# Attention inside a fused six-stage kernel: wider row maxima, narrower exponentials, another pairing of the products' query tiles

## The edit

Row maxima: a piece covers all keys of 128 queries, up to 1024 columns in a pair of banks (3 and 4, or 5 and 6), and one reduction replaces two and the joining of the two half rows. Exponentials: 512 queries each, with the banks 0, 1 and 2 in turn. Products: one result bank, 7; column group j takes the query tiles j and j + 4. The result is copied out after key tile 1 of the next head instead of 3, and is transposed in four column groups.

```diff
-EVAC_AT = 3
+EVAC_AT = 1
-ST0 = RING * N // P
+ST0 = RING * 2 * N // P
...
 class Pieces:
-        local = [("max", m) for m in range(len(scores))]
+        local = [("max", q) for q in range(NKT)]
         local.insert(out_after, ("out", 0))
         local.insert(turn_after, ("turn", 0))
...
-                    found.append((piece, place, 4 + place % 2))
+                    self.steps[n].append(((kind, q), count, 3 + 2 * (count % 2)))
...
-            self.pieces = Pieces(own, 2, len(own) // 2 + 2)
+            self.pieces = Pieces([(q + 1) * P if self.causal else N for q in range(NKT)], 1, NKT // 2 + 1)
...
+            self.halves_of = [(kt, hf) for kt in range(NKT) for hf in range(2) if width(kt) < (hf + 1) * BLK]
+            self.groups = len(self.halves_of)
+            self.upto = [len([g for g in self.halves_of if g[0] <= kt]) for kt in range(NKT)]
...
 def evacuate(n, slot):
-                nc.scalar.copy(osb[:, slot, :], ps[:, 6 + slot, 0:QW]).then_inc(s.o_evac, 1)
+                nc.scalar.copy(osb[:, slot, :], ps[:, 7, 0:QW]).then_inc(s.o_evac, 1)
...
 def exps(i, r):
-                for kt in range(NKT):
-                    lo = s.first_query(kt)
-                    act.wait_ge(s.st_done, ST0 + n * NKT + kt + 1)
+                for k, (kt, hf) in enumerate(s.halves_of):
+                    g = n * s.groups + k
+                    lo = max(0, s.first_query(kt) - hf * BLK)
+                    act.wait_ge(s.st_done, ST0 + g + 1)
...
-                    st = ps[:, 2 * (kt % 2):2 * (kt % 2) + 2, :].rearrange("p b c -> p (b c)")
-                    nc.scalar.activation(ws[:, kt, lo:N], st[:, lo:N], ACT.Exp, scale=s.scale).then_inc(s.exp_done, 1)
-                    if kt == EVAC_AT and started:
+                    nc.scalar.activation(ws[:, kt, hf * BLK + lo:(hf + 1) * BLK], ps[:, g % 3, lo:BLK], ACT.Exp,
+                                         scale=s.scale).then_inc(s.exp_done, 1)
+                    if k + 1 == s.upto[EVAC_AT] and n:
                         evacuate(n - 1, (r + 1) % 2)
...
+            def head_max(i, r, bank, q):
+                slot, keys = (r + 2) % RING, s.pieces.keys[q]
...
+                for c in range(0, keys, BLK):
+                    w = min(BLK, keys - c)
+                    diag = s.causal and c + w == keys
+                    mm = in_columns(bank + c // BLK, 0, w, qs[0:KM, slot, q * P:(q + 1) * P], ks[0:KM, slot, c:c + w],
+                                    True, not diag)
...
 def turn_max(n, slot, bank):
-                pe.wait_ge(s.row_done, n + 1)
-                return nc.tensor.transpose(ps[0:NKT, bank, 0:P], rowmax[:, slot, 0, :], ident)
+                pe.wait_ge(s.ring_out, s.pieces.last_max[n] + 1)
+                return nc.tensor.transpose(ps[0:NKT, bank, 0:P], rowmax[:, slot, :], ident)
...
 def turn_out(n, slot, bank):
-                    mm = nc.tensor.transpose(ps[:, bank, c * P:(c + 1) * P], osb[:, slot, c * P:(c + 1) * P], ident)
+                    mm = in_columns(bank, c * P, (c + 1) * P, osb[:, slot, c * P:(c + 1) * P], ident, True, True)
...
 def scores(i, r, kt):
-                if type(i) is not int or n or kt >= 2:
-                    pe.wait_ge(s.exp_done, n * NKT + kt - 1)
-                for hf in range(2):
+                for k, (own, hf) in enumerate(s.halves_of):
+                    if own != kt:
+                        continue
+                    g = n * s.groups + k
+                    if g >= 3:
+                        pe.wait_ge(s.exp_done, g - 2)
...
-                mm.then_inc(s.st_done, 1)
+                    mm.then_inc(s.st_done, 1)
...
 def values(i, r, kt):
-                pe.wait_ge(s.exp_done, n * NKT + kt + 1)
+                pe.wait_ge(s.exp_done, n * s.groups + s.upto[kt])
...
-                    pe.wait_ge(s.o_evac, n + 1)
+                    pe.wait_ge(s.o_evac, n + 2)
+                moving = ws[:, kt, :].rearrange("p (c j q) -> p j c q", c=QW // P, q=P)
                 for j in range(N // QW):
-                    lo = max(0, s.first_query(kt) - j * QW)
-                    if lo >= QW:
+                    c0 = len([c for c in range(QW // P) if s.causal and c * (N // QW) + j < kt])
+                    if c0 == QW // P:
                         continue
...
-                    mm = nc.tensor.matmul(ps[VM * j:VM * (j + 1), 6 + r % 2, lo:QW],
-                                          vr[:, slot, kt * VW:kt * VW + VM], ws[:, kt, j * QW + lo:(j + 1) * QW],
+                    mm = nc.tensor.matmul(ps[VM * j:VM * (j + 1), 7, c0 * P:QW],
+                                          vr[:, slot, kt * VW:kt * VW + VM], moving[:, j, c0:, :],
...
-                def reduce(i, r, bank, m):
-                    return v.tensor_reduce(rowmax[:, slot, c // BLK, q:q + 1], ps[:, bank, 0:w], AX.X, ALU.max)
-                def whole_rows(i, r, place):
-                    v.tensor_tensor(rowmax[:, slot, 0, q0:], rowmax[:, slot, 0, q0:], rowmax[:, slot, 1, q0:],
-                                    ALU.max).then_inc(s.row_done, 1)
+                def row_max(i, r, bank, q):
+                    wide = ps[:, bank:bank + 2, :].rearrange("p b c -> p (b c)")[:, 0:s.pieces.keys[q]]
+                    return v.tensor_reduce(rowmax[:, (r + 2) % RING, q:q + 1], wide, AX.X, ALU.max)
```

More of the change, by code:

```diff
@@ L94, with __init__ @@
 class Pieces:
-    def __init__(self, scores, turn_after, out_after):
-        self.scores = scores
-        local = [("max", m) for m in range(len(scores))]
+    def __init__(self, keys, turn_after, out_after):
+        self.keys = keys
+        local = [("max", q) for q in range(NKT)]
         local.insert(out_after, ("out", 0))
@@ L104, in __init__, with step, spread @@
         self.local, self.per = local, len(local)
-        assert self.per % 2 == 0
-        self.before, count = {}, 0
+        self.steps, self.last_max, count = {}, {}, 0
         for n in range(-2, HEADS + 1):
[L108 to L121, removed]
-                    found.append((piece, place, 4 + place % 2))
-                    k += 1
-                else:
[L125 to L133, removed]
+            self.steps[n] = []
+            for kind, q in local:
+                if 0 <= n + {"max": 2, "turn": 1, "out": -1}[kind] < HEADS:
+                    self.steps[n].append(((kind, q), count, 3 + 2 * (count % 2)))
+                    if kind == "max":
+                        self.last_max[n + 2] = count
+                    count += 1
+                else:
+                    self.steps[n].append(None)
+    def step(self, n):
+        return [p for p in self.steps[n] if p]
+    def spread(self, n):
         cuts = [round(k * self.per / (2 * NKT)) for k in range(2 * NKT + 1)]
-        return [[p for p in found[a:b] if p] for a, b in zip(cuts, cuts[1:])]
+        return [[p for p in self.steps[n][a:b] if p] for a, b in zip(cuts, cuts[1:])]
 class Stage:
@@ L203, in __init__ @@
             self.ring_out = new("ring_out")
-            self.row_done = new("row_done")
             self.msplit = new("msplit")
@@ L231, in __init__ @@
         self.first_query = width
+        if not self.kind.startswith("ffn"):
+            self.halves_of = [(kt, hf) for kt in range(NKT) for hf in range(2) if width(kt) < (hf + 1) * BLK]
+            self.groups = len(self.halves_of)
+            self.upto = [len([g for g in self.halves_of if g[0] <= kt]) for kt in range(NKT)]
 def bodies(loop, count, step):
@@ L342, in build @@
         osb = sb("osb", [P, 2, QW])
-        rowmax = sb("rowmax", [P, RING, 2, NKT])
+        rowmax = sb("rowmax", [P, RING, NKT])
         mf = sb("mf", [NKT, 2, P])
@@ L419, in step @@
                 if more:
-                    sp.wait_ge(s.st_done, ST0 + (n + 1) * NKT)
+                    sp.wait_ge(s.st_done, ST0 + (n + 1) * s.groups)
                     load(n + RING, r % RING)
@@ L613, in evacuate @@
                 act.wait_ge(s.nrm_done, n + 1)
-                nc.scalar.copy(osb[:, slot, :], ps[:, 6 + slot, 0:QW]).then_inc(s.o_evac, 1)
+                nc.scalar.copy(osb[:, slot, :], ps[:, 7, 0:QW]).then_inc(s.o_evac, 1)
             def exps(i, r):
                 n = i * ROUND + r
-                started = type(i) is not int or n > 0
-                for kt in range(NKT):
-                    lo = s.first_query(kt)
-                    act.wait_ge(s.st_done, ST0 + n * NKT + kt + 1)
-                    if started:
+                for k, (kt, hf) in enumerate(s.halves_of):
+                    g = n * s.groups + k
+                    lo = max(0, s.first_query(kt) - hf * BLK)
+                    act.wait_ge(s.st_done, ST0 + g + 1)
+                    if n:
                         act.wait_ge(s.pv_done, (n - 1) * NKT + kt + 1)
-                    st = ps[:, 2 * (kt % 2):2 * (kt % 2) + 2, :].rearrange("p b c -> p (b c)")
-                    nc.scalar.activation(ws[:, kt, lo:N], st[:, lo:N], ACT.Exp, scale=s.scale).then_inc(s.exp_done, 1)
-                    if kt == EVAC_AT and started:
```

(58 more changed lines are left out.)

## What the kernel has to compute

```python
# attn0: rotary position embedding on q and k, all keys
scores = einsum('bhnd,bhmd->bhnm', q, k) / sqrt(128)
inter  = einsum('bhnm,bhmd->bhnd', softmax(scores), v)
x = x + (inter @ Wo + bo)
# attn1: low-rank q, k, v; causal
scores = einsum('bqhd,bkhd->bhqk', Q, K) / sqrt(8)
attn   = softmax(where(tril, scores, -inf))
x = x + einsum('bhqk,bkhd->bqhd', attn, V) @ W_o
```

## The kernel as it stood

| what | value |
| --- | --- |
| time before, median of 3 | 2821.78 us (2820.58 to 2823.2) |
| the profiled execution: its time, its span | 2817.16 us, 2815.3 us |
| busy PE, DVE, ACT, POOL | 2186.6 (78%), 1720.5 (61%), 1324.5 (47%), 694.6 (25%) us |
| L1326, row maxima on DVE, x1792 | 1064.1 us busy |
| L627, exponentials on ACT, x1024 | 855.3 us busy |
| L878, products with the values on PE, x6656 | 638.4 us busy |
| 500 to 1250 us (most of attn0): PE, DVE, ACT busy | 732.2, 674.7, 532.7 us of 750 |
| 2000 to 2700 us (attn1 and a part of what follows) | 640.7, 475.5, 370.2 us of 700 |

### One profiled run, no edit

The page is one execution under the profiler, slowest core; times in us unless marked ns, Lnnn a source line. Parts: engine busy times, 40 slices in busy tenths (PEclk is TensorE's granted clock), DMA queues, the critical chain, the costliest instruction groups (busy, mean ns, idle before and its releaser), DMA issues.

```text
span 2815.3 us, 72735 instructions
## 1 busy us (share of the span) xinstructions
PE 2186.6 (78%) x30216; PEld 1373.7 (49%) x30216; DVE 1720.5 (61%) x3840; ACT 1324.5 (47%) x2260; POOL 694.6 (25%) x852
## 2 busy tenths in 40 slices
PE   1787166999999999984884177377999999994773
PEld 1676122444444444443774166324666666663673
DVE  6300676999999999966003920355777777777203
ACT  1433231777777777763432332142555555553321
POOL 0577300000000000001775157400000000000674
PEclk8799676999999999996997579766999999997897
DMA  3455322100000011102555122322111111111224
GB/s 94 133 171 161 82 75 64 31 30 30 30 30 30 31 31 31 31 7 77 181 169 149 45 53 74 99 81 65 40 38 40 39 39 39 39 32 45 56 82 118
DMA packets 150381, 189.43 MB, mean 67 GB/s; under 512 B 38176, under 2 KB 108736, under 8 KB 149952
## 3 DMA queue, kind: packets, MB, share of 16 engines
q1 hardware_dynamic: 131648, 147.33, 17.4%
q0 software_dynamic: 18432, 37.79, 5.1%
HBM read 133.66 MB, written 46.14 MB: 64 GB/s over the span
## 4 chain that ended last, share of the span: by engine, by line
PE 53%; DVE 18%; POOL 14%; issue 7%; DMA 5%; SPq 2%; ACT 1%; POOLq 0%; DVEq 0%; ACTq 0%
PE ps L803 27%; PE ps L878 15%; POOL results L947 7%; POOL work L938 6%; DVE rowmax L1326 4%; PE ps L720 3%; PE ps L732 2%; DMA work<-tokens_in,token_of 2%; PE ps L828 2%; DVE sums L1046 1%; DVE xnT L1169 1%; DVE x L1235 1%; SPq L392 1%; DMA k_parts<-parts 1%; PE ps L822 1%
## 5 line engine op out<-in xcount | busy, mean ns | idle before, releaser
L1326 DVE TENSOR_REDUCE rowmax<-ps 128x1 f32<-128x512 f32 (+3 forms) x1792 | 1064.1, 630 | 176.5 <-PE ps L803 167.1
L627 ACT ACTIVATE work<-ps 128x1024 f32<-128x1024 f32 (+7 forms) x1024 | 855.3, 837 | 533.9 <-PE ps L803 520.3
L803 PE MATMUL ps<-ks,qs 96*32 96x512 bf16 (+3 forms) x7168 | 758.2, 367 | 40.7 <-DMA ks<-k_parts 15.5
L803 PE MATMUL ps<-qs,ks 128*32 128x512 bf16 (+3 forms) x7168 | 642.3, 357 | 0.0
L878 PE MATMUL ps<-work,vr 128*32 128x256 f32 (+1 forms) x6656 | 638.4, 373 | 0.3 <-ACT work L627 0.3
L984 POOL TENSOR_TENSOR mp<-mf,nil 8x128 bf16<-8x128 f32 x128 | 57.4, 448 | 1490.0 <-DVE mf L1341 1490.0
L803 PEld LDWEIGHTS ps<-ks,qs 96*32 96x32 bf16 x7168 | 228.1, 94 | 396.0 <-DVE rowmax L1326 330.6
L938 POOL DMA_INDIRECT work<-tokens_in,token_of x288 | 279.3, 970 | 417.4 <-DVE token_of L1189 330.0
L803 PE MATMUL ps<-cbf 128*32 128x128 bf16 x4096 | 350.2, 221 | 0.0
L947 POOL DMA_INDIRECT results<-work,row_of x288 | 281.2, 976 | 95.2 <-issue 84.1
L803 PEld LDWEIGHTS ps<-qs,ks 128*32 128x32 bf16 x7168 | 258.8, 97 | 83.9 <-ACT work L627 4.0
(11 more groups left out here) (173 smaller groups left out, 1565.6 us busy)
## 6 DMA issues: line engine op xcount, KB each, us to landing
wts<-in_experts SPq DMA_DIRECT2D x80, 578.0 KB, 3.9
qs<-q_parts SPq DMA_DIRECT2D x128, 144.0 KB
ks<-k_parts SPq DMA_DIRECT2D x128, 144.0 KB
work<-results SPq DMA_DIRECT2D x64, 256.0 KB, 5.0
k_parts<-parts SPq DMA_DIRECT2D x80, 128.0 KB, 2.4
tokens_in<-xn SPq DMA_DIRECT2D x8, 1024.0 KB, 5.1
wts<-in_experts SPq DMA_DIRECT2D x16, 512.0 KB, 3.9
q_parts<-parts SPq DMA_DIRECT2D x48, 128.0 KB, 2.4
```

The costliest lines, as they stand in the source:

```text
L627: nc.scalar.activation(ws[:, kt, lo:N], st[:, lo:N], ACT.Exp, scale=s.scale).then_inc(s.exp_done, 1)
L803: mm = nc.tensor.matmul(ps[own, bank, c0:c1], weights[:, own], moving, start=start, stop=stop, skip_group_check=True)
L1326: return v.tensor_reduce(rowmax[:, slot, c // BLK, q:q + 1], ps[:, bank, 0:w], AX.X, ALU.max)
```

## On the chip

New time over old: 0.9727, so faster.

The kernel after takes 2744.79 us (median of 4 runs, 2744.32 to 2745.27) where the kernel before takes 2821.93 us: a ratio of 0.9727, 95% interval 0.9715 to 0.9738, so 77 us less.

The account below looks back on a forecast made before the run. TensorE and VectorE were taken as nearly full in the first attention stage, TensorE as the limit in the causal one. Savings of 45 us and 38 us from 2821.93 us gave 2738 us, range 2695 to 2788 us.

Parts of the forecast that it names:

- The first stage: First of two attention stages, 64 heads: a head takes 11.2 us instead of 11.92, saving 0.7 x 64 = 45 us.
- VectorE's shorter work: First attention stage: eight maxima of 1024 columns take 9.5 us, 0.8 us less a head, and joining two rows goes.
- its floor: First attention stage: TensorE's matmuls, products and two transpositions need about 10.9 us a head, an estimated minimum.
- The estimate of a wide reduction: First attention stage: one maximum over 1024 columns should take 1.23 us, about 1.19 us with the overlap seen.
- the short pieces that break the turn: First attention stage: short pieces interrupt TensorE and VectorE alternating on two single banks, where the extra 1 us arises.
- ScalarE's cost: First attention stage: sixteen exponentials at 597 ns and a 0.37 us copy make 9.9 us a head, under the floor.
- The causal stage: Attention stage with causal mask: forecast gain 0.6 x 64 = 38 us.
- The step that failed: Causal stage: TensorE is the limit; three key tiles need 128 columns where 256 were streamed, saving 0.66 us a head.
- six more matmuls a head: Causal stage: small extra matmuls take back some of the 0.66 us a head; no size given.
- fewer waits for VectorE: Causal stage: fewer waits for VectorE give some time; no size given.
- The strongest rival: Three score banks, 90% full ScalarE, one result bank stall every head: first stage 12.4 us a head, 2850 us; slower 0.08.

## Looking back

### Why the prediction was right in its total and wrong in one of its terms

**The main cause.** The kernel became faster (2821.9 to 2744.8 us) because the row maxima are made in pieces of 1024 columns, each in a pair of banks and reduced by one instruction. With everything of the change but this, the kernel took 2833.0 us, 11.6 more than the kernel before; put in on top of the other parts, the new maxima are worth 88 us. About half of that is the larger piece in its bank pair, with the short pieces in other places (43 us), and half the single reduction, which needs no joining (45 us): with the bank pairs kept and each piece reduced in two halves that are joined, the kernel took 2790.2 us.

**The first stage: right in size, its cause split in two.** The prediction said that VectorE's shorter work lets TensorE near its floor, estimated at 10.9 us a head, so that a head takes 11.2 us instead of 11.92 and the stage 45 us less. Measured: 11.30 us, and 40.5 us less (780.9 to 740.4). The estimate of a wide reduction, 1.19 us, met 1.178. But the shorter work brings only 20.5 us; with the reductions halved again and the bank pairs kept, the stage took 760.9 us. Most of the rest comes from the ring: without the new maxima the stage took 778.0. The prediction named the place, the short pieces that break the turn of two single banks, yet gave the deeper ring no term of its own. In the chain of waits before, one maximum of 0.70 us followed each of the two transpositions in a head; after, none is on the chain. So 11.30 us is about what TensorE itself takes for a head in this order of its work, and the floor was put too low: of its terms, 32 x 0.21 and 8 x 0.44 us make 10.2 and not the 10.4 that was written, and what could be won back was 0.6 us a head and not 1.

The Trainium skill's page "Advanced Engine Details and Errata", section "TRN2 Errata", says that an instruction of VectorE or ScalarE exposes its memory latency between instructions and not within one, and that one instruction may read several PSUM banks. The trace agrees for VectorE: 1.178 us for one over two banks, 1.284 for two over one.

**ScalarE's cost: right.** It was said that sixteen exponentials and a copy, 9.9 us a head, lie under the floor. ScalarE was busy 567.3/64 = 8.9 us a head in the first stage, less than the sum of the single times, since neighbouring exponentials overlap. The exponentials narrowed alone, with four score banks, left the time where it was, 2819.8 against 2819.9 us.

**The causal stage: right in total (34.6 us of 38 forecast), wrong in its cause.** The step that failed: TensorE is the limit in this stage, so that three key tiles with 128 columns where 256 were streamed give 0.66 us a head. With the old pairing put back into the new kernel the causal stage lost 21.2 us, 0.33 a head; with the new pairing put alone into the old kernel it gained 9.5 us, 0.15 a head. Two things fell short. The pairing spared TensorE 25.1 us of busy time in the new kernel and 26.8 in the old one, 0.39 and 0.42 a head in place of 0.66, as the modelled ends of matmuls show it; six more matmuls a head, which had been foreseen without a size, are in this. And TensorE was the limit only while the pairing was old: the chain of waits in this stage is then TensorE's from end to end, and with the new pairing 35.4% of it (21.7% in the old ring) runs over VectorE's maxima. In the old ring 17.3 of the 26.8 us became idle time, in the new one 3.9 of the 25.1. The prediction left the rest to fewer waits for VectorE, with no size; in fact the stage hangs on the new maxima: with everything of the change but them it took 621.0 us instead of 573.1. That the forecast total came out is thus in part luck.

**The strongest rival: a real cost, outweighed.** It was said that three score banks, a fuller ScalarE and one result bank could stall every head. Without the new maxima such a stall is seen in the causal stage: the first product of a head waited 0.39 us for ScalarE's copy of the head before, that stretch of the chain was 0.28 us longer than with the new pairing alone, and the whole kernel was slower than before, 2833.0 us. In the kernel after, the same wait is 0.2 us a head. Three score banks and the single result bank were not separated by a run of their own; the trace puts the wait at the result bank.

Small and not forecast: the result transposed at full width again took 2751.5 us, 6.7 more, nearly all of it in the causal stage.

### What to carry to other kernels

When two nearly full engines pass pieces through a small ring, price the ring beside the engines: here larger pieces and one instruction for each gave about half of 88 us apiece, and all the other parts of the change without them cost 11.6 us. Before crediting an engine with time saved, look at what is next on the chain: a saving that was forecast at 0.66 us a head showed as 0.4 in TensorE's busy time and was worth 0.15 or 0.33, as VectorE stood. Banks freed for a larger ring come from somewhere; a result bank given up shows as one wait per head at the first product, 0.39 us without the new maxima and 0.2 with them, which only the larger gain hides.

### What the runs showed of the hardware

Two maxima of 512 columns that stand next to each other overlap a little: 688 ns is the mean of one, but 974 of them fill only 625.6 us, 642 ns each. One over 1024 columns has a mean of 1219 ns and fills 1178. Exponentials of 512 columns on ScalarE do the same: 596 ns is their mean, and 922 of them fill 500.8 us, 543 ns each.

Transposing the result in four column groups of 32 takes TensorE no less time than at full width (in the first stage 0.44 us from the start of the eight matmuls to the next piece in the kernel after, 0.37 us for the two transpositions in the kernel before), yet in the causal stage it is 0.09 us a head faster. The Trainium skill's page "TensorEngine Tiling (Array Packing)", section "Tiling Modes", states that a change of the tiling mode drains TensorE and that tiles otherwise run independently. The 5.9 us in the causal stage agree with that, though no run tells a drain from other causes; the first stage, where the two kernels differ by 0.4 us, does not show it.
